# Unread matmuls of ones on TensorE, ahead of the input data and in the first three steps

### Which function is being tuned?

```python
h = concat([patches(x) @ W.T + b, txt], axis=1)            # (16, 144, 128)
h = h + attn(layernorm(h))     # causal, weights 1 + s + s*s/2 over their sum, 8 heads of 16
# product-key feed-forward, on q_tok = layernorm(h), 8 heads:
qh = q_tok @ Wq.T + bq
s, idx = top_k(einsum('nhcf,hcef->nhce', qh, keys), 8)     # two halves of 128 keys
best_s, best = top_k(all 64 sums of the two halves, 8)     # 64 experts of 16384 per token
v = gelu(q_tok . w_down[best]) * softmax(best_s)
h = h + sum(v * w_up[best])
```

### What does the change do?

It widens `ones_b` from 48 to 128 partitions, and adds matmuls of `ones_b` with itself, 128x512 in bf16, into the bank X[:, 1, :]; nothing reads their result. 24 of them come before TensorE's wait for the constants and inputs; others at the places of `work` in steps 0, 1 and 2 (`dense_step(0)`): 12 in step 0, 40 + 12 + 40 in step 1, and 16 + 12 + 40 in step 2.

```diff
-        ones_b = sb("ones_b", [3 * 2 * PH, P], BF16)
+        ones_b = sb("ones_b", [P, P], BF16)
...
+            def keep_busy(n):
+
+                for _ in range(n):
+                    mm(X[:, 1, :], ones_b[:], ones_b[:].unsqueeze(1).to_broadcast([P, SL, P]), start=True, stop=True)
+
+            def filled(*counts):
+                return lambda place: keep_busy(counts[place])
...
-                    mm(A[:, a, :], ones_b[:], brows[:, 4 * a:4 * a + 4, :].rearrange("p n e -> p (n e)"), start=False,
+                    mm(A[:, a, :], ones_b[0:3 * 2 * PH, :], brows[:, 4 * a:4 * a + 4, :].rearrange("p n e -> p (n e)"), start=False,
...
-                step(f, None, quarters_dense(i), spread(sums, i - 1, SUM) if i > 0 else nothing, dense=i,
-                     ahead=(f + 1,) if gathers(i) else None)
+                step(f, None, quarters_dense(i), spread(sums, i - 1, SUM) if i > 0 else filled(16, 0, 12, 0, 0, 0, 0, 40),
+                     dense=i, ahead=(f + 1,) if gathers(i) else None)
...
+            pe.wait_ge(s_ones, 1)
+            keep_busy(24)
             pe.wait_ge(s_const, 1)
             pe.wait_ge(s_wqk, 1)
-            pe.wait_ge(s_ones, 1)
             pe.wait_ge(s_tok, 48)
             project(0, 0)
-            step(0, 0, [None] * 3, nothing, patch=0, ahead=(1, 1))
-            step(1, 1, [None] * 3, nothing, patch=1, ahead=(2,))
+            step(0, 0, [None] * 3, filled(0, 0, 12, 0, 0, 0, 0, 0), patch=0, ahead=(1, 1))
+            step(1, 1, [None] * 3, filled(40, 0, 12, 0, 0, 0, 0, 40), patch=1, ahead=(2,))
```

### What did one profiled run look like?

The page is one execution under the profiler, slowest core; times in us unless marked ns, Lnnn a source line. Parts: engine busy times, 40 slices in busy tenths (PEclk is TensorE's granted clock), DMA queues, the critical chain, the costliest instruction groups (busy, mean ns, idle before and its releaser), DMA issues.

```text
span 1186.7 us, 20906 instructions
## 1 busy us (share of the span) xinstructions
PE 959.8 (81%) x6361; PEld 730.6 (62%) x6361; DVE 918.9 (77%) x4795; ACT 554.0 (47%) x1427; POOL 799.8 (67%) x789
## 2 busy tenths in 40 slices
PE   6744676898976798988698977698988688987999
PEld 5423263677763677674567674467784467774777
DVE  1568889797789789679889689969688979599550
ACT  1003255566245657243756344647334565527570
POOL 1057777777777777777778776778775778775700
PEclk9956768898989799988898999789998799999999
DMA  2023343587754478745377754368764367773765
GB/s 85 2 65 98 104 149 104 154 266 247 235 151 122 136 243 262 232 147 153 98 249 250 226 184 132 98 221 270 225 191 121 105 222 257 240 238 98 246 209 154
DMA packets 98690, 207.46 MB, mean 175 GB/s; under 512 B 19473, under 2 KB 24338, under 8 KB 98578
## 3 DMA queue, kind: packets, MB, share of 16 engines
q0 software_dynamic: 36864, 100.71, 28.5%
q1 hardware_dynamic: 61138, 105.15, 26.6%
q10 hardware_dynamic: 576, 0.26, 0.1%
HBM read 204.87 MB, written 1.18 MB: 174 GB/s over the span
## 4 chain that ended last, share of the span: by engine, by line
PE 59%; DVE 25%; ACT 6%; issue 6%; POOL 3%; DMA 1%; ACTq 0%; DVEq 0%
PE X L954 16%; PE X L965 14%; PE ACC L920 10%; DVE stage L692 6%; PE A L941 5%; DVE stage L691 5%; PE A L1053 5%; DVE rows L607 3%; POOL rows L406 3%; DVE top_i L636 3%; ACT rows L446 2%; PE B L1029 2%; DVE top L633 1%; PE A L1054 1%; ACT gd L455 1%
## 5 line engine op out<-in xcount | busy, mean ns | idle before, releaser
L406 POOL DMA_INDIRECT rows<-in_table,idx x768 | 796.0, 1036 | 324.5 <-issue 233.3
L446 ACT ACTIVATE rows<-rows,vals 128x128 f32<-128x128 f32 x768 | 229.6, 393 | 10.5 <-DVE vals L615 10.5
L941 PE MATMUL A<-stage 64*128 64x128 f32 x1536 | 137.4, 336 | 108.7 <-issue 66.4
L954 PE MATMUL X<-q2Td,stage 128*128 128x128 f32 x1536 | 203.6, 294 | 19.6 <-ACT stage L465 19.3
L954 PEld LDWEIGHTS X<-q2Td,stage 128*128 128x128 f32 x1536 | 197.4, 207 | 30.3 <-issue 28.1
L920 PE MATMUL ACC<-rows,ident 128*128 128x512 f32 x384 | 198.6, 658 | 10.4 <-ACT rows L446 10.4
L941 PEld LDWEIGHTS A<-stage 64*128 64x128 f32 x1536 | 120.4, 235 | 127.8 <-issue 80.4
L965 PEld LDWEIGHTS X<-stage,gd 128*128 128x128 f32 x1536 | 174.8, 192 | 5.3 <-issue 5.3
L965 PE MATMUL X<-stage,gd 128*128 128x128 f32 x1536 | 176.8, 275 | 0.0
L465 ACT ACTIVATE stage<-X 128x512 f32<-128x512 f32 x192 | 114.0, 596 | 124.9 <-PE X L954 117.1
L703 DVE TENSOR_TENSOR gd<-gd,stage 128x512 f32<-128x512 f32 x192 | 125.6, 690 | 58.3 <-ACT stage L465 57.8
(11 more groups left out here) (151 smaller groups left out, 868.7 us busy)
## 6 DMA issues: line engine op xcount, KB each, us to landing
stage<-in_down_t SPq DMA_DIRECT2D x192, 256.0 KB, 4.2
stage<-in_up_t SPq DMA_DIRECT2D x192, 256.0 KB, 3.7
rows<-in_table,idx POOLq DMA_INDIRECT x768
h<-in_txt SPq DMA_DIRECT2D x16, 64.0 KB
gd<-in_patches SPq DMA_DIRECT2D x1, 768.0 KB
out<-res SPq DMA_DIRECT2D x10, 64.0 KB
gd<-in_wq_ffn SPq DMA_DIRECT2D x1, 512.0 KB, 6.0
gd<-in_keys SPq DMA_DIRECT2D x1, 512.0 KB, 6.5
```

The lines of the kernel that those rows point to most:

```text
L406: nc.gpsimd.indirect_dma_start(rows[:, k, :], None, table, bass.IndirectOffsetOnAxis(ap=idx[:, j, k:k + 1], axis=0)).then_inc(s_rows[c], 16)
L446: ins = nc.scalar.activation(up, up, ACT.Copy, scale=vals[:, k:k + 1])
L941: last = mm(A[:, 2 * (s % 2) + h, n * P:(n + 1) * P], hot_i[r, buf, n, :], hot_w[r, buf, n, :], start=True, stop=True)
L954: last = mm(X[:, s % 2, n * P:(n + 1) * P], w[:, n, :], q2Td[:], start=True, stop=True)
```

### How fast was the old version?

| quantity | value |
|---|---|
| median of 3 runs | 1185.55 us (1179.95 to 1188.3) |
| profiled execution, its own time | 1188.47 us |
| its span in the profile | 1186.7 us |
| PE busy | 959.8 us, 81% |
| VectorE (DVE) busy | 918.9 us, 77% |
| GpSimd (POOL) busy | 799.8 us, 67% |
| ScalarE (ACT) busy | 554.0 us, 47% |
| mean granted TensorE clock | 0.892 |

### What did the forecast say?

Up to the first gather the kernel was taken as one serial chain, mostly set by TensorE. Savings of 6.2 + 1.5 + 2 + 3.5 less 1.7 gave 11.5 us, so 1174 us was predicted, range 1163 to 1183.

### What happened to the run time?

The kernel now needs 0.53% less time.

| quantity | before | after |
|---|---|---|
| median of 10 runs each | 1182.76 us (1179.22 to 1188.30) | 1176.35 us (1174.86 to 1178.20) |
| ratio after to before | | 0.9947, 95% interval 0.9932 to 0.9963 |
| profiled execution, its own time | 1188.47 us | 1176.53 us |
| its span | 1186.7 us | 1174.8 us |

The change takes 6.4 us off the median, a little over half of the 11.5 us that the sum gave. The two profiled executions stand 11.9 us apart: the one of before took longer than any of its ten timed runs. That gap between pair and median is the first thing to explain.

What follows compares the result with a forecast made beforehand.

Steps and rivals of the forecast that it cites:

- the sum: Whole kernel: savings of 6.2, 1.5, 2 and 3.5 us less 1.7 us of delay give 11.5 us.
- The first 50 us run at the lower clock level: Start of the kernel: score matmul pairs take 2.07 us at 45.84 against 1.13 at 124.88, a ratio of 1.83.
- Embedding and key folding: Step 0, 8.76 to 22.39 us: these 13.6 us shrink by 45%, saving 6.2 us.
- The 24 end 1.7 us late: Before the work at 8.76 us: unread matmuls start near 1.4, clock up after about 6 us, end near 10.5.
- Projection and scores save 1.5: Step 0, after key folding up to 29.2 us: projection and scores save about 1.5 us.
- the bias folds (32 matmuls of one column, 6.16 us) and the output matmuls 2: Step 0: they would save 4 us if the clock holds; few columns stream, so half is counted, 2 us.
- The score groups, 9.9 us, save 3.5: Step 0: the four groups of score matmuls, 9.9 us, save about 3.5 us.
- Step 1's fillers overrun little, and off the chain: Step 1: 40 unread matmuls take 11.6 us against 10.29 us idle; overruns are small and mostly off the chain.
- In step 2 the fillers and the faster sums about cancel: Step 2: faster sums and the 12 unread matmuls before the transpose about cancel.
- Nothing later swallows the shift: After the first gather: all later work hangs on the gathers, so time saved in step 0 shifts the rest forward.
- The way to slower: Start: clock stays low, 24 unread matmuls end 5.3 us late, step 0's 12 add about 2.7: 1194 us; slower, chance 0.07.

### Why the prediction came out as it did

**The main cause.** The 24 unread matmuls (fillers) ahead of the input data raise TensorE's clock before the first real matmul, at little or no cost in time. The stretch from the first embedding matmul to the end of the first transpose took 7.55 to 7.62 us in all four profiles of kernels that have them (8.86 to 16.48 in the changed kernel). Without them it took 14.04, 10.88 and 14.03 us in three profiled executions of the kernel before (called its first, second and third profile here; the first is the one whose rows stand before the change), and 10.88 in the changed kernel with the 24 taken out. All of it lies ahead of the first gather. With the 24 alone the kernel kept a ratio of 0.9950 (0.9927 to 0.9973) to before; without them the rest of the change measured 0.9993 (0.9969 to 1.0016). The whole change: 0.9947.

**Range and direction held; the gain was put too high**, 11.5 us against 6.4. That the forecast of 1174 us stands only 2.3 us from the measured 1176.35 is in part luck: it was taken off a median of three runs, 1185.55 us, and ten runs gave 1182.76. Against the profile that it was worked out from the sum did better, 9.85 us at the first gather, though two of its errors cancel in part there. Step by step:

- *The first 50 us run at the lower clock level.* This is the step that failed. It was true of the profiled run, not of the kernel. A second profile of the kernel before had the clock up at about 15.5 us: folding took 3.50 us instead of 6.50, and the first gather started at 63.21 instead of 69.52. In such a run the change moves that gather by 3.5 us; against the first profile it moves it by 9.85. The profiled run had also taken 1188.5 us, near the top of its kernel's runs. The Trainium skill, "TensorE: Matmul & The Clock Gate", Part 1, says that the chip looks at TensorE's activity in windows that run free of the kernel's start, so that the same kernel rises at different points. The three profiles bear out that the point differs from run to run (about 15.5 us in one, between 53 and 56 in the other two); that such windows are behind it, no run here shows.
- *Embedding and key folding (the matmuls from 8.76 to 22.39 before) save 6.2 us.* Measured 6.3 against the first profile, 3.3 against the second. The shrinking by nearly half was right; how much there was to shrink depended on the run.
- *The 24 end 1.7 us late.* In the changed kernel they ended at 8.60, with 0.25 us to spare: they took 7.33 us. At the higher clock a filler costs 0.22 us (40 of them in 8.80 us, in step 2 of the kernel without the 12 there), not the 0.29 worked out from an instruction that sits between others. The 6 us after which the prediction has the clock up came from no row of before. Nor are the 24 always free: with them and the 12 of step 0 alone, they took 7.85 us and held the first real matmul up by 0.3 us, and without the 12 of step 2 they took 7.58 and held it up by 0.5, since the data came sooner there.
- *Projection and scores save 1.5, the bias folds (32 matmuls of one column, 6.16 us) and the output matmuls 2.* They saved 0.4 and 0. TensorE waits about 1.9 us for ScalarE after the first transpose, the clock falls during the projection (granted 0.50 from 20 us on), and the bias folds stay at 6.16 us. What they would take at the higher clock no profile shows: they took 6.16 in each.
- *The score groups, 9.9 us, save 3.5.* From the first pair to the last bias row they took 9.7 (45.84 to 55.55). Measured 4.3 saved against the first profile, less 1.2: the 12 fillers of step 0 ran largely at the lower clock (granted 0.50, then 0.57), took 5.24 us in a wait of 3.7, and held up the transpose behind them. What is left, 3.1, is near the estimate. In the other three profiles that have these 12 they took 4.02 to 4.24 us and held it up by 0.2 us at most.
- *Step 1's fillers overrun little, and off the chain.* This held: the first 40 ended about 0.9 us after VectorE was ready for the matmuls behind them, and from 59.67 to 104 us the chain that ended last in the changed kernel is made of gathers.
- *In step 2 the fillers and the faster sums about cancel.* They didn't. The sums gained 0.85 us (3.25 instead of 4.10), and the 12 fillers cost about 2.6: VectorE had the queries ready at 111.40 and the sums ended at 113.35, but the transpose began at 115.78. The lead over the first profile fell from 9.85 us at the first gather to 8.3 after step 2. Without these 12 the scores started 1.7 us sooner after the output matmul, and ran just as fast.
- *Nothing later swallows the shift.* Roughly so. But later steps have a clock of their own, which the change doesn't touch. In the first profile of before, the matmuls after a wait of 3.85 us near 639 us ran longer at the lower clock than the same ones in the second, in the timelines of PE:

```profile
639.21 5.46 PE L954 MATMUL X<-q2Td,stage 128*128 128x128 f32 x24 [3.85 <-ACT stage L465]
644.47 4.01 PE L920 MATMUL ACC<-rows,ident 128*128 128x512 f32 x8
```

```profile
630.47 4.26 PE L954 MATMUL X<-q2Td,stage 128*128 128x128 f32 x24 [3.85 <-ACT stage L465]
634.57 3.60 PE L920 MATMUL ACC<-rows,ident 128*128 128x512 f32 x8
```

  That is 1.6 us lost in one place. From there to the end the changed kernel's lead over the first profile grew from 8.8 to 11.9 us, and the unchanged kernel's other two profiles gained as much on it (the second from 8.7 to 11.9, the third from 0.7 behind to 2.5 ahead). So this part of the pair's 11.9 us is not the change's. From the start of the first gather to the end, the eight profiles took 1111.6 to 1117.5 us, whatever the kernel: one pair of profiles can't weigh a gain of a few microseconds.
- *The way to slower* (no rise of the clock, 1194 us) did not come about.

**Open.** The timed runs have no trace. Before, 8 of the last 17 lie from 1178.9 to 1181.4 us and 9 from 1183.4 to 1188.7; that these are the two forms of the start, of the later steps, or mixtures, is not shown. Their mean granted clock points to the start. It reads 1.00 up to its first recorded change (near 22 us in the second profile, 62 in the first), so by these two profiles a late rise adds about 0.014 to the mean, an estimate. (The second profile itself reads 0.881, the first and the third 0.892.) Of the 30 timed runs of before that went with the experiments, 11 have a mean of 0.874 to 0.878 and took 1178.9 to 1180.7 us; 19 have 0.886 to 0.903 and took 1180.6 to 1188.7. Without the 24, the changed kernel's 12 runs split likewise (0.897 to 0.903: 1176.4 to 1180.3 us; 0.908 to 0.910: 1181.5 to 1188.4). In none of the four kernels with the 24 do the runs' means lie more than 0.006 apart. What the 12 of step 0 are worth in the median is not separated either: 1174.74 us with them against 1176.73 without, with overlapping intervals.

### What carries over to other kernels?

Where TensorE waits for input data, unread matmuls in that wait are worth having if the work behind them is a serial chain of matmuls: here they cost nothing where they ended before the data were there, and 0.3 and 0.5 us where they didn't. The same matmuls between dependent steps must fit a gap, at the lower clock if it isn't up yet, or they delay what they were to speed up: 12 of them in a wait of 3.7 us took 5.24, and 12 where there was no gap cost 2.6. And before one profile is taken as what a kernel does, its own time should be laid beside the spread of the timed runs: a run at the upper edge shows costs that the median doesn't have, as the first profile did here.

### What did the runs show of the hardware?

- Being busy didn't always raise the clock. In the first profile of the kernel before, TensorE worked without a gap from 8.76 to 22.80 us, on 128x128 float32 matmuls and their weight loads, at the lower level throughout; in the second, the same work was at the higher level from 15.46 us on, 7.1 us after it began. In the changed kernel the first 24 back-to-back bf16 matmuls of 512 columns took 7.33 us, with 6 of them at work from 2 to 4 us, 8 from 4 to 6 and 11 from 6 to 8: the clock had risen among them. The Trainium skill, "TensorE: Matmul & The Clock Gate", Part 1, says that the throttled state is the default and that activity releases it; the first of these stretches doesn't bear that out in so plain a form.
- The granted clock in the profile is no guide before its first recorded change: it read 1.00 for the first 60 us of the kernel before (first profile), while score pairs took 2.07 us there and 1.13 us later. Durations of one shape at two places tell the level.
